# A quantised feed-forward with a decoded first layer: y through the 30 ranks, four tiles at a time, with the loops unrolled

## The chip, the core and the metric

The kernel runs on one core of a Trainium2 chip. The metric is the device time of one execution in microseconds (us). TensorE (PE) multiplies and transposes and writes to PSUM, VectorE (DVE) and ScalarE (ACT) work on SBUF and PSUM, GpSimd (POOL) does small things here, and SyncE (SP) issues DMAs. Each engine runs its own list of instructions in order; semaphores tie the lists together.

## What is computed

```python
U = (mu @ W_dec + b_dec).reshape(B, 257, 30)          # mu 2x128, W_dec 128x7710
param = einsum('bik,kj->bij', U, V)                   # V 30x256
y = einsum('bsd,bde->bse', x, param[:, :-1]) + param[:, -1][:, None]   # x 2x1024x256
h = gelu(quant_act(y) @ quant_weight(w1).T)           # w1 1024x256
out = x + quant_act(h) @ quant_weight(w2).T           # w2 256x1024
# quant_act: a row scaled by 127/max|row|, rounded
# quant_weight: scale mean|w|, rounded to -1, 0, 1
```

All inputs and the output are float32.

## The kernel before, in words

The 2048 rows of x are 16 tiles of 128. The program has a front, in which the weights are made ready, and a part that repeats per tile.

The front: W_dec arrives in eight pieces of 480 KB (`load_wdec`). `product_u` (L504) multiplies each with mu, copied over 32 columns, so that four groups of columns of the array, 32 wide, each take another piece; the result lies in rows and is turned by 64 small products, `select_u` (L514), into u_t (30 x 256 for each batch). `decode` (L537) multiplies u_t with V to the full 256 x 256 matrix w_ada, and `decode_bias` (L528) makes the bias row, spread over 128 partitions. w1 and w2 are summed in magnitude (L762, L640), clipped (L859, L898), rounded (L681, L688, L917) and turned by transposes (L363) into w1_t and w2_t in bf16.

Per tile n:
- TensorE turns x (L407, into ps_x), ScalarE copies it to x_t (L623), TensorE multiplies x_t with w_ada (`product_y`, L428, two products of 256 columns, float32, into ps_y).
- VectorE adds the bias (L781), takes the maximum of magnitudes (L785) and makes the scale (L793, L798). ScalarE quantises (L636), TensorE turns y_q (L363, two), ScalarE copies it to yq_t (L617).
- `product_1` (L441): four products of 512 columns in bf16, into one of two ps_h. ScalarE's `gelu` (L647) writes h_sb.
- VectorE: `h_maximum` (L802), two small instructions (L807, L812), `quantise_h` (L819). TensorE: `transpose_hq`, eight transposes into ps_t (L363). ScalarE: `copy_hqt` (L617).
- `product_2` (L468): eight products of 256 columns into the one bank ps_o. VectorE's `output` (L828) scales and adds x, and SP stores the tile (L294).

The order is written out by hand as a software pipeline. In slot j TensorE does y of tile j+3, x of j+4, product_2 of j-2, the transposes of h of j-1, of y of j+2, and product_1 of j+1. VectorE does h_maximum(j), the bias of j+3, output(j-2), the maximum of y, the four small instructions in turn (one of h, one of y) and quantise_h(j). ScalarE does gelu(j), quantising y and copying x, copy_hqt(j-1) and the copy of y. Slots 2 to 9 are a loop (`Fori`), the rest is written out. The tiles are taken from the two batches in turn. The last tile is cut in halves so that its steps overlap. product_2 of tile n waits for output of tile n-1, because it writes the same bank:

```python
                if in_loop(n) or 1 <= n < NT - 2:
                    pe.wait_ge(out_ready, n)
```

SP's order of loads: three pieces of W_dec with the small tensors between them, the fourth, w1 in two halves, four pieces of W_dec, x of tiles 0 and 1, w2 in two halves, the rest of x.

Of the kernel before, what the change touches and what calls it, by code (L numbers as in the profile page):

```python
# [18 lines left out]
def adaln_ffn(nc, x, cond, w_dec, b_dec, v_dec, w1, w2, out):  # L49
# [9 lines left out]
    assert B == 2 and MU == P and D == 2 * P and H == 8 * P  # L59


    FIRST_PAIR, END_PAIR = 1, TPB - 3

    GI = 16
    GN = GI * K
    QUADS = 4
    NQ = D // (GI * QUADS)
    GROUPS = NQ * QUADS  # L70
    GPL = 2
    LOADS = GROUPS // GPL
    LOADS_FIRST = 4
# [5 lines left out]
    with ctx:  # L79
# [37 lines left out]
        w_abs = sb("w_abs", [P, H])
        s1 = sb("s1", [P, 3])
        s2 = sb("s2", [P, 3])


        x_cur = [sb(f"x_cur{k}", [P, D]) for k in range(2)]
        x_t = [sb(f"x_t{k}", [P, DC, P]) for k in range(2)]
        y_sb = [sb(f"y_sb{k}", [P, D]) for k in range(2)]
        y_q = [sb(f"y_q{k}", [P, D]) for k in range(2)]
        yq_t = [sb(f"yq_t{k}", [P, DC, P], BF16) for k in range(2)]
        h_sb = [sb(f"h_sb{k}", [P, H]) for k in range(2)]
        h_q = [sb(f"h_q{k}", [P, H]) for k in range(2)]
        hq_t = [sb(f"hq_t{k}", [P, HC, P], BF16) for k in range(2)]
        o_sb = [sb(f"o_sb{k}", [P, D]) for k in range(2)]  # L130

        y_st = [sb(f"y_st{k}", [P, 4]) for k in range(2)]
        h_st = [sb(f"h_st{k}", [P, 4]) for k in range(2)]
        last_max = sb("last_max", [P, 2])
# [17 lines left out]
        yq_low = [low_half(y_q[k][:, :]) for k in range(2)]  # L152
        hq_low = [low_half(h_q[k][:, :]) for k in range(2)]


        ps_last_hqt = [bank[:, 0:HC // 2 * P // 2].bitcast(BF16).rearrange("p (c q) -> p c q", c=HC // 2) for bank in (ps_y, ps_x)]
        ps_last_o = [ps_h[0][:, n, 0:D] for n in range(2)]


        ps_u = [ps_x, ps_y, ps_t, ps_o]  # L160
        ps_sum = [ps_h[1][:, 0, 0:1], ps_t[:, 0:1]]
        ps_sel = [bank[0:K, 0:B * P].rearrange("k (b i) -> k b i", b=B) for bank in (ps_x, ps_y)]
        ps_w1t = ps_h[1]
        ps_w2t = [ps_t, ps_o]
        ps_ulast = ps_h[0][0:K, 0, 0:B * P].rearrange("k (b q) -> k b q", b=B)
        ps_bias = ps_h[0][:, 0, :].rearrange("p (b c) -> p b c", b=B)
        ps_w_a0 = ps_h[0][:, 0, :].rearrange("p (b c) -> p b c", b=B)
        ps_w_a1 = [ps_h[0][:, 1, 0:D], ps_t[:, 0:D]]
        ps_idle = ps_h[0][:, 1, :]

# [824 lines left out]
```

## Time and profile before

| | us |
|---|---|
| median of 3 runs | 91.58 |
| range of the runs | 91.04 to 93.16 |
| the profiled execution, its own time | 91.04 |
| its span in the profile | 89.2 |
| TensorE busy | 80.3 |
| VectorE busy | 68.5 |
| ScalarE busy | 59.2 |
| GpSimd busy | 17.0 |

The span is what the profiler saw between the first and the last instruction; the execution's own time is longer by 1.84 us. Busy times are sums of an engine's instructions over the whole span, so they mix the front, the repeated part and the end.

### The profile page before, as it was taken

Reading aid. Unit: us, or ns where it says so; the run is one execution under the profiler, and the core shown is the slowest. Engines: PE = TensorE matmul, PEld = TensorE weight load, DVE = VectorE, ACT = ScalarE, POOL = GpSimd, SP = SyncE. Lnnn points to the kernel's source line nnn. Section 1 sums busy time; section 2 is a strip of 40 time slices with the busy share of each in tenths; the row PEclk is TensorE's granted clock in tenths of the full one; section 3 lists DMA queues with packets and bytes.
Section 4 is the critical chain, followed back from the end, with each engine's and each line's share of the span. In section 5 each row is a group of like instructions: output and inputs, shape, how many; then the busy total and the mean of one; then the engine's idle time right before and its main releaser. Section 6 shows DMA issues by size and latency. Waiting matters only on the chain.

```text
span 89.2 us, 2242 instructions
## 1 busy us (share of the span) xinstructions
PE 80.3 (90%) x685; PEld 54.9 (62%) x685; DVE 68.5 (77%) x172; ACT 59.2 (66%) x96; POOL 17.0 (19%) x56
## 2 busy tenths in 40 slices
PE   4979899999997997999999999999999998894860
PEld 1302147759674775687787787787787784463640
DVE  4202280736849999998999999999999999979840
ACT  6000024194475799979879879889889879789600
POOL 6100000000000604114053153153230010020000
PEclk9999999999999999999999999999999999999997
DMA  2798999999800000001011011011010110110112
GB/s 33 260 387 278 378 418 415 353 392 412 347 28 0 7 0 0 0 4 62 7 59 58 1 59 52 7 59 44 15 59 22 37 59 17 49 62 17 60 60 98
DMA packets 5401, 10.42 MB, mean 117 GB/s; under 512 B 980, under 2 KB 3602, under 8 KB 5394
## 3 DMA queue, kind: packets, MB, share of 16 engines
q1 hardware_dynamic: 5394, 10.33, 31.8%
q8 instruction: 4, 0.07, 0.3%
q14 instruction: 3, 0.02, 0.1%
HBM read 8.24 MB, written 2.10 MB: 116 GB/s over the span
## 4 chain that ended last, share of the span: by engine, by line
PE 64%; DVE 10%; issue 7%; DMA 6%; ACT 5%; SPq 5%; DVEq 0%; ACTq 0%
PE ps_y L428 13%; PE ps_h L441 12%; PE ps_o L468 10%; PE ps_t L363 6%; DMA w_dec_sb<-in_L_cond_W_dec_dram 6%; PE ps_x L407 4%; ACT h_sb L647 3%; PE ps_h L496 3%; PE ps_y L514 2%; PE ps_x L514 2%; PE ps_h L468 2%; PE ps_h L537 2%; PE ps_x L363 2%; DVE h_st L802 1%; SPq L263 1%
## 5 line engine op out<-in xcount | busy, mean ns | idle before, releaser
L802 DVE TENSOR_REDUCE h_st<-h_sb 128x1 f32<-128x1024 f32 x15 | 18.3, 1217 | 1.4 <-ACT h_sb L647 0.8
L617 ACT ACTIVATE hq_t<-ps_t 128x1024 bf16<-128x1024 int16 x14 | 14.3, 1023 | 5.4 <-PE ps_t L363 5.3
L428 PE MATMUL ps_y<-w_ada,x_t 128*128 128x256 f32 x64 | 16.9, 387 | 0.4 <-DVE y_sb L781 0.4
L647 ACT ACTIVATE h_sb<-ps_h,y_st 128x1024 f32<-128x1024 f32 x15 | 16.8, 1119 | 0.0
L441 PE MATMUL ps_h<-w_t,yq_t 128*128 128x512 bf16 x64 | 16.4, 379 | 0.0
L468 PE MATMUL ps_o<-w_t,hq_t 128*128 128x256 bf16 x112 | 14.5, 273 | 1.9 <-ACT hq_t L617 1.4
L428 PEld LDWEIGHTS ps_y<-w_ada,x_t 128*128 128x128 f32 x64 | 11.2, 189 | 4.1 <-issue 1.7
L468 PEld LDWEIGHTS ps_o<-w_t,hq_t 128*128 128x128 bf16 x112 | 10.7, 98 | 4.2 <-ACT hq_t L617 3.0
L819 DVE TENSOR_SCALAR h_q<-h_sb,h_st 128x1024 f32<-128x1024 f32 x14 | 10.9, 781 | 0.0
L336 POOL TENSOR_TENSOR h_st<-h_st,s 128x1 f32<-128x1 f32 x16 | 3.4, 214 | 34.1 <-DVE h_st L807 29.2
L363 PE MATMUL ps_t<-ident_h,h_q 128*128 128x128 bf16 x120 | 9.2, 219 | 0.8 <-ACT w_t L617 0.5
L329 POOL TENSOR_TENSOR y_st<-y_st,s 128x1 f32<-128x1 f32 x16 | 3.4, 215 | 31.9 <-DVE y_st L793 26.3
L363 PEld LDWEIGHTS ps_t<-ident_h,h_q 128*128 128x128 bf16 x120 | 7.7, 98 | 2.0 <-DVE h_q L819 1.3
L636 ACT ACTIVATE y_q<-y_sb,y_st 128x256 f32<-128x256 f32 x16 | 8.2, 515 | 0.8 <-DVE y_st L798 0.8
L322 POOL COPY x_cur<-x_sb 128x256 f32 (+1 forms) x12 | 8.7, 731 | 0.1
L496 PE MATMUL ps_h<-warm_h 128*128 128x512 bf16 x22 | 7.1, 472 | 1.3 <-POOL warm_h L304 1.3
L441 PEld LDWEIGHTS ps_h<-w_t,yq_t 128*128 128x128 bf16 x64 | 5.7, 98 | 4.0
L697 ACT COPY bias_all<-ps_h 128x512 f32<-128x512 f32 x1 | 0.6, 586 | 10.2 <-PE ps_h L528 10.2
L781 DVE TENSOR_TENSOR y_sb<-ps_y,bias_all 128x256 f32<-128x256 f32 x16 | 6.6, 416 | 0.7 <-PE ps_y L428 0.7
L623 ACT COPY x_t<-ps_x 128x256 f32<-128x256 f32 x16 | 6.0, 376 | 1.5 <-PE ps_x L407 1.5
L617 ACT ACTIVATE yq_t<-ps_x 128x256 bf16<-128x256 int16 x16 | 6.1, 379 | 1.0 <-PE ps_x L363 1.0
L785 DVE TENSOR_REDUCE y_st<-y_sb 128x1 f32<-128x256 f32 x16 | 6.6, 411 | 0.1
(102 smaller groups left out, 105.5 us busy)
## 6 DMA issues: line engine op xcount, KB each, us to landing
w_dec_sb<-in_L_cond_W_dec_dram SPq DMA_DIRECT2D x8, 480.0 KB, 6.5
w_sb<-in_L_ffn_w_dram SPq DMA_DIRECT2D x4, 512.0 KB, 8.7
out_dram<-o_sb SPq DMA_DIRECT2D x16, 128.0 KB, 1.9
x_sb<-in_x_dram SPq DMA_DIRECT2D x1, 1536.0 KB, 14.2
x_sb<-in_x_dram SPq DMA_DIRECT2D x2, 256.0 KB, 10.3
b_row<-in_L_cond_b_dec_dram SPq DMA_DIRECT2D x2, 30.0 KB
v_sb<-in_L_cond_V_dram SPq DMA_DIRECT2D x1, 30.0 KB, 4.3
mu_t<-in_cond_dram SPq DMA_DIRECT2D x1, 1.0 KB, 3.9
```

What stands on the lines that cost most here:

```text
L322: pool.tensor_copy(x_cur[k][:, :], x_tile(i, k)).then_inc(x_cur_ready, 1)
L363: return nc.tensor.transpose(dst, src, ident_h[:, :])
L428: last = nc.tensor.matmul(ps_y[:, 0:D], x_t[k][:, c, :], w_ada[:, k, c, :], start=(c == 0), stop=(c == DC - 1))
L441: last = nc.tensor.matmul(ps_h[k][:, half, :], yq_t[k][:, c, :], w1_t[:, c, half * HALF:(half + 1) * HALF], start=(c == 0), stop=(c == DC ...
L468: last = nc.tensor.matmul(dst, hq_t[k][:, t, :], w2_t[:, t, :], start=(t == 0), stop=(t == HC - 1))
L496: nc.tensor.matmul(bank, warm_h[:, 0:P], warm_h[:, :], start=True, stop=True)
L617: return nc.scalar.activation(dst, src.bitcast(I16), ACT.Copy, bias=-OFFSET)
L636: nc.scalar.activation(y_q[k][:, :], y_sb[k][:, :], ACT.Copy, bias=MAGIC, scale=y_st[k][:, 2:3]).then_inc(yq_ready, 1)
L647: nc.scalar.activation(h_sb[k][:, :], ps_h[k][:, :, :].rearrange("p a n -> p (a n)"), ACT.Gelu, scale=y_st[k][:, 3:4]).then_inc(gelu_done, 1)
L781: nc.vector.tensor_tensor(y_sb[k][:, :], ps_y[:, 0:D], bias_all[:, k, :], ALU.add).then_inc(y_sum, 1)
L802: nc.vector.tensor_reduce(h_st[k][:, 0:1], h_sb[k][:, :], AXX, ALU.max, apply_absolute_value=True).then_inc(h_max, 1)
L819: nc.vector.tensor_scalar(h_q[k][:, :], h_sb[k][:, :], h_st[k][:, 2:3], MAGIC, ALU.mult, ALU.add).then_inc(hq_ready, 1)
```

## The change

y is no longer x times the full matrix. z = x U is formed first (30 columns), and y = z V. A group is four tiles of one batch. For z the four tiles go to four column groups of the array and land on partitions 0, 32, 64 and 96 of ps_c; VectorE adds the bias row of U (`add_u_last`). For y the four tiles sit on four row groups; they are multiplied two at a time, one into ps_c and one into ps_d, and the second pair waits for the first. `decode`, `decode_bias`, w_ada and the added bias are gone. u_sb has the 256 inputs on partitions, so `select_u` now is ten products for each of eight pieces instead of 16 for each of four. The copies of the product u out of PSUM are shared between VectorE and ScalarE.

VectorE takes the maxima of y of a group in two instructions straight from PSUM and makes four scales at once; it also copies yq_t of a group (before, ScalarE did that per tile). ScalarE quantises the four tiles of y straight from PSUM and copies x_t in pairs of tiles. h_sb, h_q and hq_t have three buffers instead of two, o_sb four. GpSimd clips one half of w1 and one of w2, and copies no tile of x any more. The quantisation of h stays on VectorE. The loops are written out, and the tiles are taken batch by batch.

SP's loads: the first piece of W_dec, w1, five pieces, x of tiles 0 and 1, two pieces, x of tiles 2 and 3, w2, and x in groups of four tiles. The small tensors are loaded from ScalarE's queue.

```diff
+            for n in range(2):
+                half = slice(n * HC // 2, (n + 1) * HC // 2)
+                sp.dma_start(w1_sb[:, half, :], w1_v[:, half, :]).then_inc(s_w1[n], 16)
+            for c in range(1, 6):
+                load_wdec(c)
+            load_x(0, 0, 2, s_x[0])
+            for c in range(6, CHUNKS):
+                load_wdec(c)
...
+            def product_z(g, a):
+                b = place(g * GT)[0]
+                for q in range(GT):
+                    last = nc.tensor.matmul(ps_z[32 * q:32 * q + K, :], u_sb[:, a, b, :], x_t[:, g, q, a, :],
+                                            start=(a == 0), stop=(a == DC - 1))
...
+            def product_y(g, pair):
+                pe.wait_ge(z_copied, g + 1)
+                if pair == 1:
+                    pe.wait_ge(y_done, 2 * g + 1)
+                for i in range(2):
+                    q = 2 * pair + i
+                    last = nc.tensor.matmul(y_bank((ps_c, ps_d)[i])[:, pair, :], z_t[g % 2][32 * q:32 * q + K, :],
+                                            v_sb[32 * q:32 * q + K, :], start=True, stop=True)
...
+            for j in range(3, NT + 2):
+                s, g = j % GT, j // GT
+                if j + 1 < NT:
+                    product_1(j + 1)
+                if s == 0 and 1 <= g < NG - 1:
+                    product_z(g + 1, 0)
+                    product_z(g + 1, 1)
+                if s == 2 and 1 <= g < NG - 1:
+                    transpose_yq_group(g + 1)
...
+                product_2(j - 2)
+                if s == 0 and 1 <= g < NG - 1:
+                    product_y(g + 1, 0)
+                if j - 1 < NT - 1:
+                    transpose_hq(j - 1)
...
+                if s == 0 and 1 <= g < NG - 1:
+                    product_y(g + 1, 1)
```

ScalarE's and VectorE's repeated parts:

```diff
+            for j in range(3, NT - 1):
+                s, g = j % GT, j // GT
+                copy_hqt(j - 2)
+                gelu(j)
+                if s == 1 and 1 <= g < NG - 1:
+                    for q in (0, 2, 1, 3):
+                        quantise_y(g + 1, q)
+                if s == 2 and 1 <= g and g + 2 < NG:
+                    copy_xt(g + 2, 0, ps_d[:, :])
+                if s == 3 and g + 2 < NG:
+                    copy_xt(g + 2, 1, ps_c[:, :])
...
+            for j in range(3, NT - 1):
+                s, g = j % GT, j // GT
+                if s == 0 and 1 <= g < NG - 1:
+                    add_u_last(g + 1)
+                if s == 1 and 1 <= g < NG - 1:
+                    y_maximum(g + 1)
+                    y_scales(g + 1)
+                if s == 2 and 1 <= g < NG - 1:
+                    copy_yqt((g + 2) * GT, g + 1, 0, GT, ps_c)
+                h_maximum(j)
+                h_scales(j)
+                quantise_h(j)
+                output(j - 2)
```

The order on VectorE in the repeated part, in one slot of the kernel before (h_st holds the statistics of h, y_st those of y):

```order
L802 TENSOR_REDUCE h_st0<-h_sb0 128x1
L781 TENSOR_TENSOR y_sb1<-ps_y,bias_all 128x256
L828 SCALAR_TENSOR_TENSOR o_sb0<-ps_o,h_st0,x_sb 128x256
L785 TENSOR_REDUCE y_st1<-y_sb1 128x1
L807 TENSOR_SCALAR h_st0<-h_st0 128x1
L793 TENSOR_SCALAR y_st1<-y_st1 128x1
L812 RECIPROCAL h_st0<-h_st0 128x1
L798 RECIPROCAL y_st1<-y_st1 128x1
L819 TENSOR_SCALAR h_q0<-h_sb0,h_st0 128x1024
L802 TENSOR_REDUCE h_st1<-h_sb1 128x1
```

and in the changed kernel, from the addition of u_last of group 3 to the maximum of h of the second tile behind it (z_t, y_max and the like are the group's, h_max and the like the tile's):

```order
L698 TENSOR_SCALAR z_t1<-ps_c,u_last 128x128
L719 TENSOR_REDUCE h_max<-h_sb2 128x1
L724 TENSOR_SCALAR h_inv<-h_max 128x1
L727 RECIPROCAL h_rcp<-h_inv 128x1
L734 TENSOR_SCALAR h_q2<-h_sb2,h_rcp 128x1024
L744 SCALAR_TENSOR_TENSOR o_sb2<-ps_o,c2,x_sb 128x256
L703 TENSOR_REDUCE y_max<-ps_c 128x2
L703 TENSOR_REDUCE y_max<-ps_d 128x2
L708 TENSOR_SCALAR y_inv<-y_max 128x4
L711 RECIPROCAL y_rcp<-y_inv 128x4
L719 TENSOR_REDUCE h_max<-h_sb0 128x1
```

The output has moved from ahead of the quantisation of h to behind it, the small instructions of h now follow each other directly, and y's work comes once in four tiles.

The order on TensorE in the same part of the kernel before, one slot from the product y on:

```order
L428 MATMUL ps_y<-w_ada,x_t0 128x256 x2
L407 MATMUL ps_x<-ident,x_cur1 128x128 x2
L468 MATMUL ps_o<-w2_t,hq_t1 128x256 x8
L363 MATMUL ps_t<-ident_h,h_q0 128x128 x8
L363 MATMUL ps_x<-ident_h,y_q1 128x128 x2
L441 MATMUL ps_h0<-w1_t,yq_t0 128x512 x4
```

and in the changed kernel, a slot without and a slot with the products of group 3:

```order
L413 MATMUL ps_h0<-w1_t,yq_t 128x512 x4
L371 MATMUL ps_c<-ident,x_sb 128x128 x4
L450 MATMUL ps_o<-w2_t,hq_t2 128x256 x8
L304 MATMUL ps_t<-ident_h,h_q0 128x128 x8
L413 MATMUL ps_h1<-w1_t,yq_t 128x512 x4
L377 MATMUL ps_c<-x_t,u_sb 30x128 x8
L450 MATMUL ps_o<-w2_t,hq_t0 128x256 x8
L389 MATMUL ps_c<-v_sb,z_t1 128x256
L389 MATMUL ps_d<-v_sb,z_t1 128x256
L304 MATMUL ps_t<-ident_h,h_q1 128x128 x8
L389 MATMUL ps_c<-v_sb,z_t1 128x256
L389 MATMUL ps_d<-v_sb,z_t1 128x256
```

product_1 has moved to the head of the slot, the transposes of h still stand behind product_2, and the first pair of y stands between those two once in four tiles.

## Rows read from the trace of the kernel before

**Rows 1.** Windows: busy us and instructions of each engine, then clock, DMA share.

```profile
core 0: us, PE busy (x) PEld busy (x) DVE busy (x) ACT busy (x) POOL busy (x), PEclk, DMA share, GB/s
48.00:56.00 8.00, 8.00 (x67) 6.46 (x66) 7.74 (x24) 7.17 (x13) 3.51 (x9) 1.00 0.15 49
```

**Rows 2.** The chain that ended last, 51 to 55 us: start, us, what.

```profile
51.05 0.86 PE ps_y L428 x4
...
52.14 0.87 PE ps_o L468 x8
53.01 0.45 PE ps_t L363 x8
...
53.57 0.86 PE ps_h L441 x4
54.43 0.86 PE ps_y L428 x4
```

**Rows 3.** Timeline of VectorE: start, us, what, and idle before.

```profile
51.73 0.75 DVE L819 TENSOR_SCALAR h_q<-h_sb,h_st 128x1024 f32<-128x1024 f32 x1
52.45 1.22 DVE L802 TENSOR_REDUCE h_st<-h_sb 128x1 f32<-128x1024 f32 x1
...
55.02 0.75 DVE L819 TENSOR_SCALAR h_q<-h_sb,h_st 128x1024 f32<-128x1024 f32 x1
```

**Rows 4.** Timeline of all engines, 74 to 79 us, the links between them.

```profile
74.23 0.47 DVE L828 SCALAR_TENSOR_TENSOR o_sb<-ps_o,h_st,x_sb 128x256 f32<-128x256 f32 x1
...
74.85 1.03 PE L468 MATMUL ps_o<-w_t,hq_t 128*128 128x256 bf16 x8 [0.33 <-DVE o_sb L828]
...
76.14 0.62 PE L363 MATMUL ps_t<-ident_h,h_q 128*128 128x128 bf16 x8 [0.26 <-DVE h_q L819]
...
76.80 1.02 ACT L617 ACTIVATE hq_t<-ps_t 128x1024 bf16<-128x1024 int16 x1 [0.52 <-PE ps_t L363]
77.13 0.47 DVE L828 SCALAR_TENSOR_TENSOR o_sb<-ps_o,h_st,x_sb 128x256 f32<-128x256 f32 x1
77.52 0.14 DVE L807 TENSOR_SCALAR h_st<-h_st 128x1 f32<-128x1 f32 x1
77.70 0.16 DVE L812 RECIPROCAL h_st<-h_st 128x1 f32<-128x1 f32 x1
77.72 0.38 ACT L617 ACTIVATE yq_t<-ps_x 128x256 bf16<-128x256 int16 x1
...
77.90 0.75 DVE L819 TENSOR_SCALAR h_q<-h_sb,h_st 128x1024 f32<-128x1024 f32 x1
77.98 1.12 ACT L647 ACTIVATE h_sb<-ps_h,y_st 128x1024 f32<-128x1024 f32 x1
...
79.14 1.22 DVE L802 TENSOR_REDUCE h_st<-h_sb 128x1 f32<-128x1024 f32 x1 [0.48 <-ACT h_sb L647]
```

**Rows 5.** Groups by line and shape: count, busy us, mean ns, idle before.

```profile
L636 ACT ACTIVATE y_q<-y_sb,y_st 128x256 f32<-128x256 f32 x16 | 8.2, 515 | 0.8 <-DVE y_st L798 0.8
...
L322 POOL COPY x_cur<-x_sb 128x256 f32 x8 | 6.6, 828 | 0.1
...
L944 DVE TENSOR_REDUCE last_max<-h_sb 128x1 f32<-128x512 f32 x2 | 1.3, 671 | 0.0
```

**Rows 6.** Timeline of the front, and of the page the DMA rate by slice.

```profile
10.38 1.00 PE L504 MATMUL ps_y<-w_dec_sb,mu_rep 128*32 128x480 f32 x4 [0.44 <-DMA w_dec_sb<-in_L_cond_W_dec_dram]
...
13.33 1.12 PE L514 MATMUL ps_x<-pick,u_row 128*30 128x8 f32 x32
...
16.13 1.01 PE L504 MATMUL ps_t<-w_dec_sb,mu_rep 128*32 128x480 f32 x8
...
32.41 1.22 DVE L802 TENSOR_REDUCE h_st<-h_sb 128x1 f32<-128x1024 f32 x1
```

```profile
GB/s 33 260 387 278 378 418 415 353 392 412 347 28 0 7 0 0 0 4 62 7 59 58 1 59 52 7 59 44 15 59 22 37 59 17 49 62 17 60 60 98
```

**Rows 7.** Timeline of the last output, and the window of the end.

```profile
86.24 0.48 DVE L828 SCALAR_TENSOR_TENSOR o_sb<-ps_h,h_st,x_sb 128x256 f32<-128x256 f32 x1 [0.39 <-PE ps_h L468]
```

```profile
88.00:89.20 1.20, 0.00 (x0) 0.62 0.10 32
```

More of the change, by code:

```diff
@@ L128, in adaln_ffn @@
[L128 to L133, printed above, removed]
+        x_t = sb("x_t", [P, NG, GT, DC, P])
+        z_t = [sb(f"z_t{k}", [P, P]) for k in range(2)]
+        y_q = [sb(f"y_q{k}", [P, GT, D]) for k in range(2)]
+        yq_t = sb("yq_t", [P, NG, GT, DC, P], BF16)
@@ new lines, in adaln_ffn @@
+        y_max = sb("y_max", [P, NG, GT])
+        y_inv = sb("y_inv", [P, NG, GT])
+        y_rcp = sb("y_rcp", [P, NG, GT])
+        c1 = sb("c1", [P, NG, GT])
+        NH = 3
+        h_sb = [sb(f"h_sb{k}", [P, H]) for k in range(NH)]
+        h_q = [sb(f"h_q{k}", [P, H]) for k in range(NH)]
+        hq_t = [sb(f"hq_t{k}", [P, HC, P], BF16) for k in range(NH)]
+        h_max = sb("h_max", [P, NT])
+        h_inv = sb("h_inv", [P, NT])
+        h_rcp = sb("h_rcp", [P, NT])
+        c2 = sb("c2", [P, NT])
@@ L151, in adaln_ffn @@
         w2_low = low_half(w2_q[:, :, :].rearrange("p a h -> p (a h)")).rearrange("p (a q t) -> p a t q", a=DC, t=HC)
[L152 to L160, printed above, removed]
+        yq_low = [low_half(y_q[k][:, :, :].rearrange("p t c -> p (t c)")) for k in range(2)]
@@ L161, in adaln_ffn @@
+        hq_low = [low_half(h_q[k][:, :]) for k in range(NH)]
+        ps_hqt = ps_t[:, :].bitcast(BF16).rearrange("p (c q) -> p c q", c=HC)
+        ps_u = [bank[0:KG * 32, 0:CF * KK] for bank in (ps_t, ps_o)]
+        ps_sel = [bank[:, 0:KK * KG * B].rearrange("p (k g b) -> p k g b", k=KK, g=KG) for bank in (ps_c, ps_d)]
+        ps_ulast = ps_h[0][:, 0, 0:B]
+        ps_idle = ps_h[0][:, 1, :]
         ps_sum = [ps_h[1][:, 0, 0:1], ps_t[:, 0:1]]
-        ps_sel = [bank[0:K, 0:B * P].rearrange("k (b i) -> k b i", b=B) for bank in (ps_x, ps_y)]
@@ L360, in _ @@
+            scale_h(NT - 1)
         @block.tensor
@@ L432, in product_1, with transpose_x @@
-            def product_1(n, k):
-                pe.wait_ge(yqt_copied, n + 1)
-                if not in_loop(n) and n == 0:
+            def transpose_x(g, pair, bank):
+                for i in range(2):
+                    b, t = place(g * GT + 2 * pair + i)
+                    for c in range(DC):
+                        last = nc.tensor.transpose(xt_bank(bank)[:, i, c, :], x_sb[:, b, t, c * P:(c + 1) * P], ident[:, :])
+                last.then_inc(xt_done, 1)
+            def product_z(g, a):
[3 more added lines that the diff above has]
+                                            start=(a == 0), stop=(a == DC - 1))
+                if a == DC - 1:
+                    last.then_inc(z_done, 1)
@@ new lines, in _ @@
+            pe.wait_ge(yqt_copied, 3)
+            transpose_x(1, 1, ps_c)
+            product_1(2)
+            pe.wait_ge(xt_copied, 4)
+            product_z(1, 0)
+            product_z(1, 1)
+            transpose_w2()
+            product_y(1, 0)
+            product_y(1, 1)
+            transpose_hq(0)
+            product_1(3)
+            transpose_yq_group(1)
+            product_2(0)
+            pe.wait_ge(s_x[3], 16)
+            transpose_x(2, 0, ps_d)
+            transpose_hq(1)
```

1018 lines of the change are left out of this document (438 added, 580 removed).

## Prediction

> **What bounds the kernel now.** I read the windows by stretch first. In the middle of the program TensorE is busy for the whole of the eight microseconds shown, with VectorE at 7.74 and ScalarE at 7.17 beside it, and no DMA to speak of [rows 1]. The chain that ended last runs there on TensorE alone, which means that nothing else is waited for, and gives the period: the product y of one tile starts at 51.05 and of the next at 54.43, so 3.38 us a tile, of which y takes 0.86 (ps_y), the second product 0.87, the eight transposes of h 0.45 and the first product 0.86 [rows 2]. VectorE's own period, from one h_q at 51.73 to the next at 55.02, is 3.29 [rows 3]: only 0.09 below. So a change that takes work from TensorE alone can win 0.09 a tile at most, 1.4 us over 16 tiles, unless VectorE's work or its waits change too. The program's ends are fixed costs: the first h maximum starts at 32.41 [rows 6], the last output ends at 86.72, and 2.48 of the 89.2 us of span follow it [rows 7]. The profiled execution took 91.04, which is 1.84 over its span; the median of the runs shown is 91.58, so my sum stands 0.54 low against it, and what the measurement can tell from no change is about 2%, 1.8 us.
>
> **TensorE's part of the change.** y goes from two products of 256 columns (0.86 a tile) to z, two of 128 columns into four column groups, and y, one of 256 columns over 30 rows, two tiles at a time. Column groups do run side by side here: the eight instructions of the product u, four groups of 480 columns in two passes, take 1.01 us together, where one group alone would take most of that [rows 6]. 0.87 of it is streaming and 0.14 the end of the last, so z of four tiles is 2 x 128/480 x 0.87 + 0.14 = 0.60. Row groups side by side stand in no row. Bounds for a pair of y: 0.43 + 0.14 if both run together, 0.86 + 0.14 if one after the other; the second pair waits for the first. I take 0.6 a pair, 1.2 for four tiles, since it is the same array cut the other way. So y falls from 3.44 to 1.8 per four tiles, and TensorE needs about 2.9 a tile instead of 3.38.
> The Trainium skill (TensorE: Matmul & The Clock Gate, Part 3: Packing small matmuls) says that tiles on different 32-row groups run concurrently, 3.07 times faster for four. By that page the pair is 0.6, and by the serial bound 1.0; both pairs of a group lie mostly in time that TensorE waits anyway, so the sum moves by under 1.5 us.
>
> **VectorE's part.** What stays per tile is the maximum of h, two small instructions, the quantisation and the output. Before, y's instructions stood between them; now each small one waits for the one ahead of it: the maximum takes 1.22 + 0.04, then 0.18 and 0.20 to the quantisation (77.52, 77.70, 77.90) [rows 4]; the quantisation gives way to what follows after 0.72 [rows 3], the output after 0.39 (77.13 to 77.52) [rows 4]: 2.75. Per group of four: the addition of u_last, 0.3; two maxima over 512 columns, 2 x 0.67 [rows 5]; two small ones, 0.4; the copy of yq_t, 0.65: 2.65, or 0.66 a tile. Sum 3.41, against 3.29. VectorE gains nothing.
>
> **The new cycle.** The orders show what decides. In the new kernel output(j-2) stands behind quantise_h(j); product_2(j-1) waits for that output, since ps_o is one bank; transpose_hq(j) stands behind product_2(j-1); copy_hqt(j) waits for it, and ScalarE's gelu(j+2) stands behind copy_hqt(j); h_maximum(j+2) waits for gelu(j+2). That closes from tile j to j+2. Its steps, from the start of quantise_h(j): 0.72 to the output, 0.47 for it, 0.12 until product_2 starts [rows 3, 4], 0.87 for that [rows 2], 0.62 for the transposes and 0.03 to the copy, 0.92 until the gelu starts (76.80 to 77.72), 1.12 for it, 0.04 to the maximum, then 1.26, 0.18 and 0.20 [rows 4]. Sum 6.55 for two tiles, 3.27 a tile, in which VectorE idles 0.5. In the kernel before, output(j-2) stood ahead of quantise_h(j), and copy_hqt(j-1) behind gelu(j), so nothing of this bound.
> Twice (groups 2 and 3, at tiles 4 to 6 and 8 to 10) a group's work falls into the cycle. The two maxima and small ones (1.7) stand ahead of h_maximum(5), whose cycle has only 0.5 to spare: 1.1 lost there. Then four quantisations of y, 4 x 0.42 with 0.1 behind the last [rows 5], stand ahead of copy_hqt(4): it starts 1.7 late, and so do gelu(6) and all even tiles. I take 1.7 for each of the two groups, 3.4.
>
> **Up to the first maximum of h.** In the kernel before the fourth piece of w_dec, 1.97 MB into the queue, is waited for until 10.38 [rows 6]. Now w1 is ahead, so at 2.03 MB stands the second piece: 10.4. From there TensorE has seven products u of 320 columns (0.58 each, 4.1), eight selections of 20 instructions (1.12 for 32 [rows 6], so 0.66 each, 5.3; before they were 64 products, 4.2 in all), and transposes and a total, 2.3: 22.1, by when the last piece (5.24 MB in; 18.8 at the 0.39 MB per us that the page gives for these microseconds) [rows 6] has long landed. So w1 first costs nothing that shows, and wins nothing either, since y waits for all eight pieces. Then adding b_dec 0.2, z 0.6, u_last 0.35, y 1.3, maxima 1.3, small ones 0.4, quantising 0.55, transposing and copying 0.65: 27.4. VectorE's h_maximum(0) stands behind add_u_last(1), and that behind TensorE's product_1 three times (2.6), four transposes of y, eight of x, the total and z(1) (2.2) and its own 0.3: 32.6, against 32.41.
> GpSimd clips half of each weight now. A copy of a quarter of that size takes 0.83 in rows [rows 5]; four times that is 3.3; if most of the 0.83 is start-up, 1.5. At either it ends before its rounding is due.
>
> **The sum.** 32.6, then 1.64 to the start of quantise_h(0): 34.3. Before the next one come rounding w2 (0.75, after 0.7), its 16 transposes (0.95), y of group 1 (1.2), its maxima and small ones (1.8) and the maximum unit (1.64): 41.3, so 7.0 after the one ahead, where a tile in the middle of the kernel before takes 3.4. Tile 2 waits for four quantisations of y (1.7), copy_hqt(0) and gelu(2) (2.0): 45.1. Six cycles of 6.55 and 3.4 bring quantise_h(14) to 87.8. Then output, two half maxima, three small ones: 3.1, 90.9; output(13) 0.87, product_2(14) 1.0, transposes 0.4, copies 0.75, the last product 1.05, output 0.5: 95.5. With 2.48 behind it a span of 98.0, with 1.84 a time of 99.8, which is the forecast.
>
> **Rivals.**
> The cycle doesn't bind, because a link is shorter than I read it. Then VectorE runs back to back from 32.6: 15 units of 2.75 (41.3), group 1 without its addition 2.35, two more groups 5.3, w2 1.4, the last tile 2.0 to its quantisation and 3.3 behind it (0.72, 0.4, 0.6, 1.05, 0.5), and 2.48: 90.7 of span, 92.5 in time. This is the case on the other side: not slower by 2%. It decides if the output is out 1.0 us earlier against the quantisation, for the cycle is 6.55 and two units are 5.5. For it: VectorE is 97% busy now [rows 1], so it may stay what is late. Against it: each link stands in a row, and ps_o has one reader.
> Faster: VectorE back to back, and the front 3.0 shorter because the selections hide behind the loads and w1 is ready early: 89.5. Against it: TensorE's 11.7 us from 10.4 on are counted from rows, and y waits for the last of them.
> The clock: it is granted at 1.00 (2.4 GHz) in the middle [rows 1], but behind TensorE's last work, which the output of 86.24 follows, it falls, to 0.62 in the last 1.2 us, so partly to the 1.2 GHz level [rows 7]. The new kernel has nothing for TensorE from about 8 to 10.4, and 11.7 us of its work on the path follow; if the clock stood at 1.2 GHz through them, their streamed parts (seven products, the transposes, the total: about half) would double, at most 5.7; half of that is 2.9: 102.7.
> The Trainium skill (TensorE: Matmul & The Clock Gate, Part 1) says that an idle TensorE drops to half clock and that going without gaps keeps it up. The last row agrees; in the front no row shows such a gap.
> Row groups don't run together: 0.4 for each pair that stands in the path, 3 of them: 101.0; it is in the range.
>
> **How the numbers follow.** Forecast case 0.64; clock falls 0.12; row groups serial 0.06; cycle doesn't bind 0.12; faster 0.06. Slower by over 2% is all but the last two, 0.82; same 0.12; faster 0.06. The lower cases are 0.18 together and a cycle that binds in part lies between them and the forecast, so the range goes down to 92.0 and leaves out the faster case and a part of the other; upward it takes in the clock's 102.7.
>
> **What would show it.** Right: VectorE waits for ScalarE's h_sb before most maxima, about 0.5 each; quantise_h starts alternate so that two tiles take 6.5; TensorE's busy share in the middle is near 85%, its waits being for o_sb and hq_t; h_maximum(0) near 32.6 and quantise_h(1) near 41.3. Wrong: no waits of VectorE for h_sb (the cycle), a granted clock below 1.00 from 8 to 30, a pair of y at 1.0, h_maximum(0) before 31.

## The result, and the profile after

| | before | after |
|---|---|---|
| median of 12 runs each, us | 91.78 | 113.69 |
| range of these runs | 90.48 to 95.12 | 110.34 to 116.89 |
| profiled execution, its own time | 91.04 | 111.88 |
| its span | 89.2 | 110.1 |
| TensorE, VectorE, ScalarE, GpSimd busy | 80.3, 68.5, 59.2, 17.0 | 83.7, 64.8, 54.0, 9.5 |

Executions of one kernel differ by up to 6%, so kernels are compared below by the mean of those executions that lie within 1.5% of the kernel's fastest, called its mean: 90.98 before and 111.34 after.

The ratio is 1.224, with a 95% interval of 1.211 to 1.237. The change makes the kernel slower, as forecast, but by 20.4 us by the means and 21.9 by the medians, where the forecast had 8 and its highest rival stood at 102.7.

The clock is read first. This is the page's line of the granted clock in 40 slices of 2.75 us of the changed kernel; a 9 is 0.9 or more:

```profile
PEclk9999555699975599755599999999999999996569
```

The windows of the changed kernel show what TensorE did in such stretches (columns as in [rows 1]; the last three are the granted clock, the DMA share and GB/s):

```profile
8.00:12.00 4.00, 1.13 (x7) 0.37 (x7) 1.22 (x1) 0.19 (x2) 0.00 (x0) 0.88 1.03 396
12.00:16.00 4.00, 4.00 (x47) 3.17 (x44) 1.62 (x5) 1.17 (x2) 1.24 (x1) 0.50 1.03 405
16.00:20.00 4.00, 4.00 (x60) 3.15 (x59) 1.02 (x2) 1.37 (x2) 0.47 (x1) 0.50 1.03 405
...
28.00:32.00 4.00, 1.40 (x8) 0.66 (x8) 1.97 (x5) 0.31 (x3) 0.30 (x1) 0.94 0.00 0
32.00:36.00 4.00, 3.63 (x14) 1.57 (x15) 2.13 (x4) 2.33 (x5) 0.00 (x0) 0.50 0.00 0
...
48.00:56.00 8.00, 7.27 (x42) 4.89 (x41) 6.96 (x14) 4.45 (x8) 0.67 (x3) 0.54 0.00 0
64.00:72.00 8.00, 6.75 (x62) 4.79 (x60) 7.39 (x16) 7.30 (x11) 0.68 (x3) 1.00 0.11 36
88.00:96.00 8.00, 5.67 (x48) 3.57 (x47) 6.24 (x12) 5.54 (x6) 0.38 (x2) 1.00 0.09 33
```

The pattern of the first two is the same. TensorE waits (1.13 us busy in 8 to 12, 1.40 in 28 to 32), the clock then stands at 0.50, the 1.2 GHz level, while TensorE is full of work, and comes back late. A busy share of 4.00 in 4.00 at 0.50 is not more work, but the same work at half speed. In the repeated part at 1.00 TensorE is busy for 84% (64 to 72) and 71% (88 to 96): it is no longer the bound that it was in [rows 1]. Only from 72 to 80, where a group's z and y fall, is it busy for the whole stretch.

TensorE's timeline of the front, against [rows 6]:

```profile
11.01 1.29 PE L317 MATMUL ps_o<-w_dec_sb,mu_rep 128*32 128x320 f32 x6 [2.87 <-DMA w_dec_sb<-in_L_cond_W_dec_dram]
12.08 1.23 PE L329 MATMUL ps_c<-pick,u_row 96*32 96x6 f32 x20
...
27.22 0.70 PE L377 MATMUL ps_c<-x_t,u_sb 128*30 128x128 f32 x16
28.48 0.45 PE L389 MATMUL ps_c<-v_sb,z_t 30*128 30x256 f32 x1 [0.57 <-DVE z_t L698]
...
28.81 0.37 PE L389 MATMUL ps_d<-v_sb,z_t 30*128 30x256 f32 x1
...
32.34 0.40 PE L304 MATMUL ps_t<-ident_h,y_q 128*128 128x128 bf16 x2 [2.31 <-ACT y_q L573]
...
33.12 1.89 PE L413 MATMUL ps_h<-w_t,yq_t 128*128 128x512 bf16 x4
```

From 8.14, where the program's first fillers end, TensorE waits 2.87 for the second piece of W_dec. Then one piece takes 1.29 and its selection 1.23, and the first product of h (33.12) 1.89 where the same four take 1.04 at 2.4 GHz (in the run with all fillers, below). The two row groups do run side by side: the four products of a pair, of which the first and the last stand here, take 0.70 together (28.48 to 29.18), though each alone takes 0.37 to 0.48; z of four tiles takes 0.70.

VectorE's timeline, the steps that set a tile's pace; the last row is the last output, against [rows 7]:

```profile
40.82 1.21 DVE L719 TENSOR_REDUCE h_max<-h_sb 128x1 f32<-128x1024 f32 x1
...
51.01 0.76 DVE L734 TENSOR_SCALAR h_q<-h_sb,h_rcp 128x1024 f32<-128x1024 f32 x1
...
54.67 0.75 DVE L734 TENSOR_SCALAR h_q<-h_sb,h_rcp 128x1024 f32<-128x1024 f32 x1
...
91.39 0.75 DVE L734 TENSOR_SCALAR h_q<-h_sb,h_rcp 128x1024 f32<-128x1024 f32 x1
...
107.26 0.48 DVE L744 SCALAR_TENSOR_TENSOR o_sb<-ps_h,c,x_sb 128x256 f32<-128x256 f32 x1 [1.52 <-PE ps_h L450]
```

The same two tiles, 2 and 12, in VectorE's timeline of the kernel before:

```profile
41.31 0.75 DVE L819 TENSOR_SCALAR h_q<-h_sb,h_st 128x1024 f32<-128x1024 f32 x1
...
75.33 0.75 DVE L819 TENSOR_SCALAR h_q<-h_sb,h_st 128x1024 f32<-128x1024 f32 x1
```

So the 20.9 us that the span grew by are: up to tile 2, 54.67 against 41.31, 13.4; ten tiles in the middle, 36.72 against 34.02, 2.7; from tile 12 to the end of the last output, 16.35 against 11.39, 5.0; and 0.1 less behind it.

In the middle, the chain that ended last no longer runs on TensorE alone, as in [rows 2], but round three engines. This is one turn of it in the changed kernel (start, us, what):

```profile
84.88 0.06 DVE h_q L734
84.94 0.61 issue
85.55 0.49 DVE o_sb L744
86.04 0.14 issue
86.17 1.03 PE ps_o L450 x8
87.21 0.46 PE ps_t L304 x8
...
87.69 0.04 ACT hq_t L552
...
87.82 0.79 issue
88.61 1.12 ACT h_sb L582
...
89.75 1.23 DVE h_max L719
...
91.00 0.17 DVE h_inv L724
...
91.19 0.17 DVE h_rcp L727
...
91.39 0.06 DVE h_q L734
```

From the quantisation of tile 10 to that of tile 12 this is 6.51 us, and the next turn, to 97.90, is 6.51 too. The view of waits has both ends of it:

```profile
PE ps_o L450 <- DVE o_sb L744: 8.2, 8, 2.2
...
DVE h_max L719 <- ACT h_sb L582: 4.4, 6, 1.9
```

### The profile page after: what moved, and what is told of

Its sections match the earlier page's. It is cut to its first block, busy times and chain, and to the rows that moved or that the text cites. A ratio compares the mean times of both kernels' runs of the same rounds, so it can differ in the third digit from the quotient of the medians.

```text
span 110.1 us, 1971 instructions
## 1 busy us (share of the span) xinstructions
PE 83.7 (76%) x756; PEld 54.8 (50%) x756; DVE 64.8 (59%) x133; ACT 54.0 (49%) x72; POOL 9.5 (9%) x34
## 4 chain that ended last, share of the span: by engine, by line
PE 44%; DVE 21%; ACT 12%; issue 11%; DMA 8%; SPq 2%; ACTq 0%; DVEq 0%
PE ps_o L450 8%; DVE h_max L719 8%; DMA w_dec_sb<-in_L_cond_W_dec_dram 8%; ACT h_sb L582 6%; DVE y_max L703 5%; PE ps_c L389 4%; PE ps_t L304 4%; PE ps_h L413 4%; PE ps_c L329 4%; PE ps_o L317 3%; ACT y_q L573 3%; DVE o_sb L744 3%; ACT hq_t L552 3%; PE ps_d L329 2%; PE ps_t L317 2%
## 5 line engine op out<-in xcount | busy, mean ns | idle before, releaser
L719 DVE TENSOR_REDUCE h_max<-h_sb 128x1 f32<-128x1024 f32 x15 | 18.2, 1213 | 4.7 <-ACT h_sb L582 4.4
L582 ACT ACTIVATE h_sb<-ps_h,c 128x1024 f32<-128x1024 f32 x15 | 16.7, 1114 | 1.7 <-PE ps_h L413 1.7
L734 DVE TENSOR_SCALAR h_q<-h_sb,h_rcp 128x1024 f32<-128x1024 f32 x15 | 11.3, 753 | 0.5
L744 DVE SCALAR_TENSOR_TENSOR o_sb<-ps_o,c,x_sb 128x256 f32<-128x256 f32 x15 | 7.2, 479 | 2.7 <-PE ps_o L450 2.7
L573 ACT ACTIVATE y_q<-ps_c,y_rcp 128x256 f32<-128x256 f32 x8 | 3.5, 471 | 8.7 <-DVE y_rcp L711 8.7
L389 PE MATMUL ps_c<-v_sb,z_t 30*128 30x256 f32 x16 | 6.5, 491 | 0.9 <-DVE z_t L698 0.6
L389 PE MATMUL ps_d<-v_sb,z_t 30*128 30x256 f32 x16 | 6.6, 497 | 0.0
L317 PE MATMUL ps_o<-w_dec_sb,mu_rep 128*32 128x320 f32 x24 | 4.3, 595 | 2.9 <-DMA w_dec_sb<-in_L_cond_W_dec_dram 2.9
L329 PEld LDWEIGHTS ps_c<-pick,u_row 96*32 96x32 f32 x80 | 5.1, 158 | 2.0 <-issue 2.0
L329 PE MATMUL ps_c<-pick,u_row 96*32 96x6 f32 x80 | 4.9, 200 | 0.0
```

The lines of the kernel that those rows point to most:

```text
L317: last = nc.tensor.matmul(dst, mu_rep[:, :, :].rearrange("p r b -> p (r b)"), chunk[:, :, g * KK:(g + 1) * KK], start=True, stop=True)
L329: last = nc.tensor.matmul(dst, u_row[c % 2][:, k, :], pick[0:KG * 32, :, :].rearrange("p g b -> p (g b)"), start=True, stop=True)
L389: last = nc.tensor.matmul(y_bank((ps_c, ps_d)[i])[:, pair, :], z_t[g % 2][32 * q:32 * q + K, :], v_sb[32 * q:32 * q + K, :], start=True, s ...
L573: nc.scalar.activation(y_q[g % 2][:, q, :], y_bank((ps_c, ps_d)[q % 2])[:, q // 2, :], ACT.Copy, bias=MAGIC, scale=y_rcp[:, g, q:q + 1]).t ...
L582: nc.scalar.activation(h_sb[k][:, :], ps_h[n % 2][:, :, :].rearrange("p a n -> p (a n)"), ACT.Gelu, scale=c1[:, n // GT, n % GT:n % GT + 1 ...
L719: nc.vector.tensor_reduce(h_max[:, n:n + 1], h_sb[n % NH][:, :], AXX, ALU.max, apply_absolute_value=True).then_inc(h_max_ready, 1)
```

## The experiments

Two theories had to be told apart and sized. The cycle: the output behind the quantisation costs time in every tile. The clock: the new order makes TensorE wait in the front and at the end, and the 1.2 GHz that follows costs most of what the forecast lacked. Twelve kernels ran in four sets, each beside runs of the kernel before on the same chip; its means there were 91.04, 90.59, 91.01 and 91.07. Each experiment below is given with its median, its mean and the range of its executions; differences are between means, and starts and stretches are those of the profiled execution.

### Fillers against the clock

`keep_warm(n)` is the kernel's own helper for products whose result nobody reads. The first run puts 12 where TensorE waits for the second piece of W_dec:

```diff
+            keep_warm(12, ps_idle)
             product_u(1)
```

> The changed kernel with twelve more products on zeros (512 columns each) ahead of the wait for the second piece of w_dec, where TensorE idled from 8.1 to 11.0 us. Theory A, the front is late because TensorE's clock stands at 1.2 GHz after that gap: granted clock 1.00 from 11 to 22 us, the 16.2 us from product_u(1) to z shrink by about 4, h_maximum(0) at 36 to 37 instead of 40.8, time 108 to 111 (later gaps still throttle). Rival B, the front is late because of the loads and the copies of u (0.70 us each): less than 1 us gained, h_maximum(0) above 40.

Median 107.31, mean 106.38 (106.23 to 108.29): 5.0 below the changed kernel, and below the 108 to 111 that were expected. Its windows, at the same stretches:

```profile
12.00:16.00 4.00, 3.91 (x78) 2.94 (x76) 2.55 (x6) 2.36 (x3) 1.71 (x1) 1.00 1.03 404
...
28.00:32.00 4.00, 3.18 (x13) 1.57 (x15) 2.13 (x4) 2.33 (x5) 0.02 (x1) 0.50 0.00 0
```

From 12 to 16 TensorE issues 78 products where it issued 47: the same list, at the full clock. The first maximum of h starts at 36.40 instead of 40.82. The next wait still leads to 0.50. So the second run fills the others as well: 10 more in front of the transposes of y of the first group, 14 in front of those of w2, and 8 each before product_2 of tiles 13 and 14.

```diff
+            keep_warm(10, ps_h[1][:, 0, :])
...
+            keep_warm(14, ps_d[:, :])
...
+                if NT - 1 <= j <= NT:
+                    keep_warm(8, ps_d[:, :])
```

> As the run before, with ten more such products in the wait for the maxima of y of group 0, fourteen ahead of the transposes of w2 and eight ahead of product_2 in the last two slots but one. Theory A: granted clock 1.00 throughout, h_maximum(0) at 34 to 35, quantise_h(1) near 43, the tail behind quantise_h(14) 2 us shorter; 10 us less in all, time 102 to 105. Rival B: the extra products only take the place of waits, less than 2 us gained, time above 111.

Median 103.71, mean 103.63 (103.46 to 105.05), ratio 1.145 (1.131 to 1.160), as expected in time: 7.7 us of the changed kernel's 20.4 go. Nothing was taken out of the program and work was added, so that they are clock. Its clock still isn't whole:

```profile
24.00:28.00 4.00, 2.95 (x14) 1.38 (x14) 1.99 (x5) 0.22 (x2) 0.13 (x1) 0.74 0.10 39
28.00:32.00 4.00, 3.73 (x21) 1.70 (x20) 1.78 (x4) 1.96 (x5) 0.17 (x1) 0.84 0.00 0
```

and nine of the fillers, begun at 26.58 behind a wait, took 3.46 us and held up y's transposes until 29.87; in the run before they began at 28.40. A filler that starts after the clock has fallen is paid for at the low clock, on the path. The tail shrinks from 9.84 (quantisation of tile 14 to the end of the last output) to 7.93.

The same theory must hold in the kernel before. It has 14 such products in its front (4 from 7.97, 4 from 12.37, 6 from 14.39); this run leaves them out:

```diff
-            keep_warm(4, ps_idle)
...
-            keep_warm(4, ps_idle)
...
-            keep_warm(6, ps_idle)
```

> The kernel before without the fourteen products on zeros between its pieces of u (4, 4 and 6). Theory A, waits of TensorE in the front cost clock: the granted clock falls to 0.5 for some microseconds between 8 and 22, h_maximum(0) comes 1 to 4 us later than 32.4, time 93 to 95. Rival: its waits are short enough (2 us at most each), the clock stays 1.00 and the time is within 0.5 of before.

Median 98.58 (96.65 to 101.91). Even the fastest is 5.6 over the kernel before, where 2 to 4 were expected: the right sign, and a larger size. The windows of its profiled execution, the longest of its four, so that the place counts here and not the total:

```profile
8.00:12.00 4.00, 1.23 (x6) 0.19 (x4) 0.66 (x1) 0.00 (x0) 0.00 (x0) 0.94 0.98 367
12.00:16.00 4.00, 4.00 (x21) 1.87 (x18) 1.78 (x2) 0.60 (x2) 0.00 (x0) 0.50 1.01 412
```

One wait in 8 to 12, and the clock stays at 0.50 through all the windows up to 36, in which TensorE is hardly idle. So at least 5.6 us of the kernel before's speed rest on those 14 products; the changed kernel has none between 8.14 and 11.01.

### The output ahead of the small instructions

Output(j-2) moves from behind quantise_h(j) to behind h_maximum(j), where the kernel before had it, and nothing else changes:

```diff
                 h_maximum(j)
+                output(j - 2)
                 h_scales(j)
                 quantise_h(j)
-                output(j - 2)
```

> The changed kernel with output(j-2) on VectorE moved from behind quantise_h(j) to between h_maximum(j) and the two small instructions. Theory C, the cycle over output, product_2, transposes, copy_hqt, gelu and h_maximum sets the repeated part: its two-tile period of 6.52 falls to VectorE's own 5.5 to 5.6 where no group work stands, the stretch from quantise_h(2) to quantise_h(14) from 43.2 to 39 or less, time 109 to 110. Rival D, VectorE or ScalarE is full anyway: period stays above 6.3, less than 1 us gained, time above 112.5.

Median 106.78, mean 106.44 (105.76 to 107.74), ratio 1.170 (1.157 to 1.183): 4.9 below the changed kernel, and below the 109 to 110 that were expected. From the quantisation of tile 2 to that of 14 it takes 39.5 instead of 43.2, and the tail 7.2 instead of 9.8. The order in the front is unchanged, and in the profiled execution it was 2.2 slower up to tile 2 (56.91 for 54.67): behind a wait of 1.54 the clock stood at 0.50 from 9.9 to 26.7. The chain of this kernel, one turn:

```profile
85.39 1.03 PE ps_o L450 x8
86.43 0.56 PE ps_t L304 x8
...
87.14 0.79 issue
87.93 1.12 ACT h_sb L582
...
89.08 0.06 DVE h_max L719
89.14 1.07 issue
90.21 0.48 DVE o_sb L744
```

(This is its longest execution, 107.74; its clock is 1.00 in this stretch.) The turn, from one quantisation to the next but one (85.54 to 90.98), is now 5.44 for two tiles, 1.07 less. From the start of the maximum to the output it takes 1.13 here; in the changed kernel 1.64 to the quantisation and 0.67 more to the output, 2.31. That is 1.18 less, and the transposes give 0.10 back. So the cycle is shown by taking out its link. A shorter cycle of the same kind stays, and lies close to VectorE's own pace in this order: from 85.54 to 88.15 it runs one tile without a wait in 2.61. That is less than the 2.75 of the forecast, which had the small instructions waiting for the maximum.

Both together, the second and the third run in one:

> Both edits, all the extra products and the output ahead. If A and C hold and are independent: gains of 10 and 4 add up, time 98 to 101. If the two share a path (the cycle only binds at low clock, or the clock falls because of the cycle's waits) the sum is clearly less than both gains together, time 102 or more. Either way it shows whether the kernel comes near the 91.6 of the kernel before once clock and cycle are mended: I expect it not to.

Median 99.62, mean 99.20 (98.37 to 101.31), ratio 1.089 (1.069 to 1.110), as expected. The two gains nearly add: 7.7 and 4.9 apart, 12.1 together. In the tail they do not: apart they take 1.9 and 2.7 off it, together 2.7. With the output ahead the clock there is 1.00 even without fillers (100 to 104), where the changed kernel has 0.50, so that this part can be put down to either.

The fillers did not keep the clock in this profiled execution. It fell at about 8.0, before any wait for W_dec, and came back at 11.1, while they ran:

```profile
7.35 5.31 PE L308 MATMUL ps_h<-warm_h 128*128 128x512 bf16 x16
```

In the run with all fillers the same 16 take 3.63. They outlasted the wait, and the second piece began at 12.59 instead of 11.17. Behind them the clock was 1.00 up to 45, so that the front can be read here as it is with the clock kept: 12.1 from the second piece to z (12.59 to 24.73) and 11.0 from z to the first maximum of h (35.70).

### Is it the place of w1 in the queue?

w1 goes behind the fourth piece of W_dec again, so that the second piece comes early:

```diff
+            for c in range(1, 4):
+                load_wdec(c)
...
-            for c in range(1, 6):
+            for c in range(4, 6):
...
-            pe.wait_ge(s_w1sum, 2)
-            total(w1_sum, ps_sum[0])
...
+            pe.wait_ge(s_w1sum, 2)
+            total(w1_sum, ps_sum[0])
```

> The changed kernel with one part undone: w1 is loaded behind the fourth piece of w_dec, as in the kernel before, and the products, copies and selections of pieces 1 to 3 are put ahead of the sums of w1 on each engine; no extra products. If w1 first is what opened the gap in which TensorE's clock fell, the waits for w_dec are 1.5 us at most, the granted clock stays 1.00 from 8 to 22 us, h_maximum(0) starts at 36 to 37 instead of 40.8 and the time is about 107, like the run that filled the first gap. Rival: the clock falls here as well (TensorE waits for w1 instead), or w1 comes later on the path; then h_maximum(0) is at 40 or later and the time 111 or more.

Median 112.19, mean 110.69 (110.64 to 114.14): 0.7 below the changed kernel, a miss against the 107 expected. TensorE's timeline says why:

```profile
14.02 0.61 PE L347 MATMUL ps_h<-w_sum,ones 128*128 128x1 f32 x4 [1.81 <-DVE w_sum L667]
17.18 1.01 PE L306 MATMUL ps_h<-ident_h,w_q 128*128 128x128 bf16 x8 [2.56 <-ACT w_q L606]
```

The wait is not gone. It has moved from W_dec at 8 to w1 at 12 and 15, 4.4 us together where there were 2.87. The clock falls behind it here as well, but for less long: 16.7 to 20.0, where the changed kernel has 11.0 to 21.2. In sum the first maximum of h starts at 39.56 instead of 40.82. So w1 later saves clock and pays for it with longer waits; w1 first isn't by itself what makes this front slow.

> The run with both edits (99.6), but w1 loaded behind the fourth piece of w_dec and without the twelve extra products of the first gap. If the order of these loads matters only through the clock, the time is the same, 99 to 101. If w1 first really brings y or h forward, this one is 1 us or more slower; if the later pieces of w_dec were on the path, 1 us or more faster.

Median 103.11, mean 102.80 (102.19 to 103.80): 3.6 more than the run called both. This version leaves out the 12 fillers, since their wait is gone, and gets the new waits unfilled (2.46 and 2.56): its clock is 0.52 from 16 to 20 and 0.63 from 20 to 24. It can't say what the order of the loads alone is worth, as the clock changed with it. A version with w1 later and its own wait filled wasn't tried.

### What is left of the front

The remaining runs look for what stays when clock and cycle are seen to. The unit of tile 0 on VectorE (maximum, small ones, quantisation) goes ahead of the scale and clipping of w2:

```diff
+            h_maximum(0)
+            h_scales(0)
+            quantise_h(0)
...
-            h_maximum(0)
-            h_scales(0)
-            quantise_h(0)
```

> The run with both edits (99.6), and on VectorE h_maximum(0), its two small instructions and quantise_h(0) moved ahead of the scale of w2, into a wait. Theory E: behind the first maximum of h the path is VectorE's own list (quantise_h(0), rounding w2, transposes of w2, y of group 1, its maxima), so quantise_h(1), at 44.9 in that run, comes 1.5 to 2.3 earlier and the time falls to 97.5 to 98. Rival: TensorE and ScalarE set it (product_1(2), z of group 1), less than 0.5 gained.

Median 97.52, mean 97.27 (96.79 to 99.41), 1.9 less, as expected in time; quantise_h(1) came 1.2 earlier (43.64), a little less than the 1.5 expected. Then y of the second group goes ahead of w2's transposes on TensorE, with its maxima and quantisations ahead of w2's on the other two:

```diff
-            keep_warm(14, ps_d[:, :])
-            transpose_w2()
...
+            pe.wait_ge(s_s2, 1)
+            keep_warm(8, ps_t[:, :])
+            transpose_w2()
```

> As the run before, and y of group 1 ahead of the transposes of w2 on TensorE, its maxima ahead of rounding w2 on VectorE, its quantisations ahead of copying w2_t on ScalarE; extra products six instead of ten and eight instead of fourteen. Theory E: y of group 1 no longer waits for w2, 2 us more at least, time 95 to 96. Rival: w2 is then late by as much (transposes of h wait for ps_t and w2_t), less than 0.7 gained.

Median 96.98, mean 95.84 (95.27 to 98.06): 1.4 less, where 2 was expected. Tile 2 is quantised at 46.45 against 47.58, and tile 14 at 83.94 against 85.46.

Two further runs: in both the copy of w2's second half stands later, with 14 fillers for 8, and output(13) ahead of the last tile's half maxima; the second also splits the four quantisations of y over two slots.

```diff
-            keep_warm(8, ps_t[:, :])
+            keep_warm(14, ps_t[:, :])
...
-                if s == 1 and 1 <= g < NG - 1:
-                    for q in (0, 2, 1, 3):
+                if s in (1, 2) and 1 <= g < NG - 1:
+                    for q in ((0, 2), (1, 3))[s - 1]:
```

> The best order so far (y of group 1 early, fast runs 95.3 to 96.4), with h_maximum(1) to quantise_h(1) ahead of the copy of w2_t on VectorE, which idles 2.0 us there, output(13) ahead of the half maxima of the last tile, and fourteen extra products again ahead of the transposes of w2. Theory: quantise_h(1) moves from 43.3 to 42 or less, the end from quantise_h(14) 0.7 shorter; time 93 to 94.5. Rival: gelu(2) behind quantising y and copying w2_t on ScalarE sets tile 2, so less than 0.5 gained.

> As the run before, and the four quantisations of y of groups 2 and 3 on ScalarE split over two slots, with the transposes and the copy of yq_t later. Theory F: the two stretches of 4.2 and 3.7 us a tile (tiles 5, 6, 9 and 10) come from these four standing in front of copy_hqt; 6 of them shrink so that 1 to 2 us go, time 92 to 93.5. Rival G: VectorE's own group work (1.7 us ahead of h_maximum) makes them, then tile 5 and 9 stay at 4.2 and only tiles 6 and 10 change, less than 1 us.

Both missed. The first: median 96.57, mean 96.49 (96.33 to 98.26), ratio 1.063 (1.052 to 1.074), 0.7 more than the run before it. Tile 1 is quantised 2.4 earlier (40.84), but tile 2 1.0 later (47.47), and the fillers are at fault once more:

```profile
36.82 4.33 PE L308 MATMUL ps_t<-warm_h 128*128 128x512 bf16 x14
```

Fourteen of them took 4.33 us at a clock of 0.61, and w2's transposes stood behind, until 40.98. The second: median 101.97 (99.60 to 103.16), ratio 1.127 (1.114 to 1.140), at least 3.1 worse. This edit moved more than the quantisations: y's transposes went to the end of the slot, behind those of h, and VectorE's copy of yq_t behind quantise_h. In the profiled execution, the one of 99.60, TensorE then waits for that copy ahead of product_1, and the clock falls behind the wait (0.79 from 72 to 80):

```profile
75.56 1.08 PE L413 MATMUL ps_h<-w_t,yq_t 128*128 128x512 bf16 x4 [1.94 <-DVE yq_t L668]
```

The products of the second layer at 76.43 take 1.91, where they take 1.04 at 68.09.

The quantisations of tiles 10, 11 and 12 start at 74.15, 79.16 and 83.20, up to 5.0 apart. What splitting the quantisations is worth by itself wasn't separated.

The last is the run before these two with only output(13) moved, ahead of the last tile's half maxima:

```diff
+            output(NT - 3)
...
-            output(NT - 3)
```

> The run with y of group 1 early (fast runs 95.3 to 96.4), and only output(13) moved ahead of the half maxima of the last tile, so that product_2(14) no longer waits for the quantisation of the last tile. Theory C carried to the end of the program: the last output ends 0.6 to 0.9 earlier behind quantise_h(14) than the 7.18 us of that run, time 94.5 to 95.7. Rival: copy_hqt(14) on ScalarE sets the start of product_2(14), less than 0.2 gained. Either way it is the best version and stays slower than the kernel before, by 3 to 5%.

Median 95.00, mean 94.80 (94.51 to 98.17), ratio 1.041 (1.032 to 1.051), as expected in time; its tail is 6.82, against 7.18 without the edit, 0.36 less where 0.6 to 0.9 was expected. It is the fastest that I found of the new scheme, and still slower than the kernel before. Its marks in VectorE's timeline:

```profile
31.35 1.22 DVE L725 TENSOR_REDUCE h_max<-h_sb 128x1 f32<-128x1024 f32 x1 [0.50 <-ACT h_sb L588]
...
42.76 0.76 DVE L740 TENSOR_SCALAR h_q<-h_sb,h_rcp 128x1024 f32<-128x1024 f32 x1
...
45.93 0.75 DVE L740 TENSOR_SCALAR h_q<-h_sb,h_rcp 128x1024 f32<-128x1024 f32 x1
...
90.03 0.48 DVE L750 SCALAR_TENSOR_TENSOR o_sb<-ps_h,c,x_sb 128x256 f32<-128x256 f32 x1 [1.17 <-PE ps_h L450]
```

Tile 12 is quantised at 78.25. So, against the kernel before, it loses 4.6 up to tile 2 (45.93 to 41.31), wins 1.7 in ten tiles (32.32 to 34.02), and loses 0.9 behind (12.26 to 11.39). The loss in front lies behind tile 0: the first maximum of h is 1.1 earlier than in the kernel before (31.35 to 32.41), and the quantisation of tile 1 is 5.0 later (42.76 to 37.79).

## Why the prediction was wrong in size and right in direction

**The repeated part was right.** The cycle was written down link by link, 6.55 for two tiles; the chain has the same links and 6.51. The two groups that fall into it were to add 1.7 each: tiles 4 to 6 take 8.14 and tiles 8 to 10 7.95, so 1.6 and 1.4. From the quantisation of tile 2 to that of 14 the forecast had 42.7, the trace 43.2. The rival in which the cycle doesn't bind is out, by the experiment with the output ahead.

**The step that failed** is the one on the front that reads "From there TensorE has seven products u ... 22.1", with "So w1 first costs nothing that shows". Its count of work is right: with the clock kept, one piece and its selection take 1.27, from 11.17 to 12.44, in the run with all fillers, where the forecast had 1.24. Its clock is wrong. TensorE's work from the second piece to the start of z takes 16.2 us (11.01 to 27.22) and was priced at 11.9; from z to the first maximum of h 13.6, priced at 10.3; and the piece itself came 0.6 late, at 11.0. Together 8.2: the first maximum at 40.82 instead of 32.6. Where the clock stood at 1.00, in the run called both, the same two stretches take 12.1 and 11.0: so 6.7 of the 8.2 are clock, and 0.9 is work that was sized too small. Between the maximum and the quantisation of tile 2 another 1.4 was lost (13.9 for 12.5; 12.8 with all fillers), and the clock is 0.54 from 48 to 56.

**The rival of the clock was the right mechanism, and mis-sized.** I had it at 2.9 us and a chance of 0.12. It was for one place (8 to 22), with only the streamed half of the work doubled and half of that taken. Three things were missed. The short products slowed as well: 20 of the selection's, six columns wide, take 1.23 at 0.50 and 0.77 at 1.00, and the gap ahead of each selection 0.35 and 0.17. The clock came back only after 21. And the waits repeat, before the transposes of y and w2 and at the end; for each I had counted the wait and not what it does to the work after it. By the runs with fillers it is 5.0 for the first wait and 7.7 in all; at least, since those fillers cost something themselves.
The Trainium skill (TensorE: Matmul & The Clock Gate, Part 1) says that one keeps TensorE without gaps to keep its clock. The runs agree, and say that the rule speaks against this change: it deserved a larger chance than I gave it.

**The end.** From the quantisation of tile 14 to the end of the last output I had 7.7; it took 9.8. With fillers it took 7.9. The last eight products of the second layer take 1.38, and those of tile 14 1.89, where [rows 4] has 1.03.

**Small terms.** A pair of y was put at 0.6, and takes 0.70; z was put at 0.60, and takes 0.70. Row groups run side by side, so that rival is out.
The Trainium skill (TensorE: Matmul & The Clock Gate, Part 3) says that they do, and the pair from 28.48 on agrees. GpSimd's clip of half a weight takes 1.71, inside the bounds of 1.5 and 3.3.

**The account** of the forecast's span of 98.0 against 110.1: 9.6 by tile 2, of it 0.6 the later piece, 1.2 work sized too small and 7.7 clock; 0.5 in the repeated part; 2.1 at the end; 0.1 less behind it. Sum 12.1.

**The account of the change**, by spans of the profiled executions, each step an experiment: 110.1, with fillers 101.7, the output ahead as well 97.6, tile 0 earlier 95.0, y of the second group earlier 93.5, output(13) earlier 92.9, the kernel before 89.2. So of 20.9 us, 8.4 are clock at waits, 4.1 the output's place, 4.7 the order of front and end. By the means the steps are 7.7, 4.4 and 4.4, and 3.8 stay; with the output's step taken first they would be 4.9 for it and 7.2 for the clock. The last 3.7 were not taken apart by a run. The trace says where they lie: not ahead of the first tile, which is 1.1 earlier than before, but between tiles 0 and 2. The chain that ended last goes there, from the quantisation of tile 0 to the transposes of its h (32.99 to 41.18), through the scale and clip of w2, then the addition, y, maxima and quantisations of the whole second group, and the copy of w2. In the kernel before, w2 is clipped and rounded by 31.92, ahead of the first maximum of h, and y of only one tile stands between tiles 0 and 1. That this order is the whole of the 3.7 is argued, not shown.

**What became of the gain.** There is one: in the best version ten tiles take 1.7 us less than before, 0.17 a tile, where I had allowed 0.09 if TensorE alone had less to do. From 48 to 80 VectorE is busy there for 7.4 to 7.7 of each 8 us and TensorE for 7.0 to 8.0; which of the two gives the 1.7 isn't shown. It doesn't pay for what front and end lose in that version, 4.6 and 0.9.

## What to carry to other kernels

When a change takes work from the busiest engine or makes it wait somewhere new, look at what the other engines wait for in turn before pricing the saving: here an output moved by a few short instructions closed a cycle over three engines. Price a wait of TensorE with the work behind it: list the stretch after it at half the clock, up to where a row shows the clock back, and do so for each such wait. Idle products that an old order needed belong to that order. A new order needs its own, begun before the wait and fewer than would outlast it; and even then look at the clock that they got.

## What the runs showed of the hardware that was not expected

- One wait of 2.87 us (8.14 to 11.01) was followed by a granted clock of 0.50 up to about 21, though TensorE was busy throughout 12 to 20. In the kernel before without its idle products, behind a wait of 2.77, the clock stood at 0.50 from 12 to 36, with TensorE busy for 23.99 of these 24 us. The length goes by no rule that these runs show: 16.7 to 20.0 behind w1's waits, 9.9 to 26.7 behind one of 1.54. Twelve more products at the wait (16 in 3.63, 0.23 us each) avoid it in seven of eight profiled kernels; in the eighth the clock fell for 3.1 us while they ran.
- Ahead of each selection, between the weight loads of a piece (128 rows by 32 columns) and its own (96 by 32), the loads stand still for 0.34 to 0.36 at 1.2 GHz and 0.16 to 0.17 at 2.4 GHz (first at 11.55 and at 21.79), for no wait that the trace names.
- The copy of the 96 x 320 rows of u from PSUM takes 0.70 or 0.71 on ScalarE (four from 12 to 26 us) and 0.70 to 0.74 on VectorE (three); the forecast had left it out.
